# Six token lists in front of the attention loop, two inside it

**Profiler page.** One profiled execution on the slowest core, in us unless ns is written; L12 is line 12 of the kernel. 1 busy time (PEld: TensorE's weight loads), 2 busy tenths in 40 slices (PEclk: granted clock), 3 DMA queues, 4 the chain that ended last, 5 costly groups with the idle time before them and its releaser, 6 DMA issues.

```text
span 494.7 us, 11107 instructions
## 1 busy us (share of the span) xinstructions
PE 413.6 (84%) x4052; PEld 201.4 (41%) x4053; DVE 396.2 (80%) x1063; ACT 316.3 (64%) x489; POOL 218.0 (44%) x301
## 2 busy tenths in 40 slices
PE   3676556789999999999999999999999864199882
PEld 3342452223333333433433343333333244199772
DVE  8788956859999999899879979999999754646551
ACT  2435200149888897788767868888888942068661
POOL 3200187653425368458528624544003000367775
PEclk9888655559999999999989989999999965579997
DMA  8032610001121211220120010010000031021210
GB/s 259 1 105 72 173 20 7 6 26 27 27 76 26 60 49 26 49 58 25 28 58 2 8 36 3 8 38 3 2 2 3 24 95 55 25 66 58 60 37 17
DMA packets 20438, 21.22 MB, mean 43 GB/s; under 512 B 5964, under 2 KB 16016, under 8 KB 20384
## 3 DMA queue, kind: packets, MB, share of 16 engines
q1 hardware_dynamic: 14928, 16.12, 11.3%
q0 software_dynamic: 5168, 4.00, 3.9%
q10 hardware_dynamic: 288, 0.39, 0.2%
HBM read 14.41 MB, written 7.27 MB: 44 GB/s over the span
## 4 chain that ended last, share of the span: by engine, by line
PE 53%; DVE 24%; POOL 8%; issue 8%; ACT 3%; DMA 3%; POOLq 0%; DVEq 0%; ACTq 0%
PE OP L1534 17%; PE ST L1516 16%; DVE tile_max L1091 11%; POOL G L579 4%; DVE PR L961 2%; PE OP L1543 2%; DMA KV<-rows_dram,owner 2%; POOL out L712 2%; PE ST L1666 2%; PE SC L1417 2%; PE SC L1655 2%; PE ST L1493 1%; PE SC L1471 1%; PE OP L1621 1%; PE SC L1469 1%
## 5 line engine op out<-in xcount | busy, mean ns | idle before, releaser
L1091 DVE TENSOR_REDUCE tile_max<-SC 128x1 f32<-128x410 f32 (+1 forms) x512 | 269.0, 576 | 28.6 <-PE SC L1469 26.1
L814 ACT ACTIVATE PR<-ST 128x1024 f32<-128x1024 f32 (+1 forms) x224 | 214.8, 961 | 31.6 <-PE ST L1516 29.0
L579 POOL DMA_INDIRECT G<-kv_dram,idx x104 | 107.2, 1031 | 135.1 <-ACT PR L814 74.3
L1534 PE MATMUL OP<-PR,VS 128*32 128x256 f32 x1536 | 124.5, 397 | 2.9 <-POOL VS L628 1.7
L1516 PE MATMUL ST<-QS,KT 51*128 51x512 bf16 (+1 forms) x416 | 122.2, 393 | 2.2 <-DMA QS<-MT 1.5
L1469 PE MATMUL SC<-KT,QS 48*128 48x410 bf16 x256 | 81.1, 360 | 2.5 <-ACT KT L774 1.0
L1516 PEld LDWEIGHTS ST<-QS,KT 51*128 51x128 bf16 (+1 forms) x416 | 29.8, 95 | 91.5 <-issue 63.7
L1534 PEld LDWEIGHTS OP<-PR,VS 128*32 128x32 f32 x1536 | 36.0, 110 | 37.3 <-ACT PR L814 22.6
L703 POOL DMA_INDIRECT KV<-rows_dram,owner x23 | 24.4, 1062 | 50.9 <-DVE owner L1297 44.2
L1471 PE MATMUL SC<-KT,QS 48*128 48x409 bf16 x128 | 45.4, 355 | 0.8 <-DVE tile_max L1091 0.3
L1473 PE MATMUL SC<-KT,QS 48*128 48x358 bf16 x128 | 43.1, 336 | 1.1 <-DVE tile_max L1091 1.1
(11 more groups left out here) (262 smaller groups left out, 543.1 us busy)
## 6 DMA issues: line engine op xcount, KB each, us to landing
kv_dram<-KV SPq DMA_DIRECT2D x4, 512.0 KB, 2.9
WE<-in_w_fc SPq DMA_DIRECT2D x8, 256.0 KB
WE<-in_w_proj SPq DMA_DIRECT2D x8, 256.0 KB
G<-kv_dram,idx POOLq DMA_INDIRECT x104, 2.4
q_parts_dram<-QP SPq DMA_DIRECT2D x3, 512.0 KB, 3.8
QS<-q_parts_dram SPq DMA_DIRECT2D x16, 96.0 KB
X<-in_x SPq DMA_DIRECT2D x4, 256.0 KB, 5.8
QS<-q_parts_dram SPq DMA_DIRECT2D x16, 64.0 KB
```

The source lines that it names most:

```text
L579: pool.indirect_dma_start(G[:, i % 2, slot_of(s), :], None, kv_dram, bass.IndirectOffsetOnAxis(ap=idx[:, i, s:s + 1].bitcast(U32), axis=0) ...
L814: nc.scalar.activation(PR[:, k, 0:cols], ST[:, (KSTEPS * n + k) % 2, 0:cols], ACT.Exp, scale=float(D) ** -0.5).then_inc(exp_done, 1)
L1091: v.tensor_reduce(tile_max[:, n % 2, at_col:at_col + 1], bank(RING_AT["unit", u])[:, 0:410 - f], AX.X, ALU.max).then_inc(s_reduced, 1)
L1534: last = mm(OP[32 * g:32 * g + 32, at_q:at_q + 256], VS[:, i % 2, tile, :], PR[:, k, 512 * e + at_q:512 * e + at_q + 256], start=first and ...
```

**Old kernel.**

| what | value |
|---|---|
| time, median of 3 runs | 495.38 us (495.0 to 495.52) |
| the profiled execution: its time / its span | 496.46 us / 494.7 us |
| busy: PE, DVE, ACT, POOL | 413.6, 396.2, 316.3, 218.0 us |
| chain that ended last, by engine | PE 53%, DVE 24%, POOL 8%, issue 8% |
| chain that ended last, the gathers (L579) | 4% |
| gathers of the loop's keys and values (L579) | 104, mean 1031 ns |
| index writes of the five lists in front (L1043), start | 58.69, 61.51, 64.56, 67.38, 70.43 us |
| granted TensorE clock, by fortieths of the span (12.4 us each), tenths | 9888655559999999999989989999999965579997 |

**Task.**

```python
_, top_idx = jax.lax.top_k(rs_t, k_keep)          # k_keep = int(2048 * 0.4)
keep = keep.at[..., top_idx].set(True)
sparse = jnp.where(keep[:, :, None, :], attn, NEG_INF)
w = jax.nn.softmax(sparse, axis=-1)
out = jnp.einsum('bhqk,bhkd->bhqd', w, v)
```

**Modification.**

`AHEAD`, the number of lists made in front of the loop, goes from 5 to 6. `LIST_BESIDE`, which was {11: 5, 15: 6, 19: 7} (chunk: list), becomes {15: 6, 19: 7}. The tiles `B0` (inside `WE`) and `B1`, which have one slot per list in front, grow by a slot each. For room in SBUF the small tile `TE`, used in the feed-forward, moves into `H1`.

```diff
-AHEAD = 5
+AHEAD = 6
 LIST_AFTER = 12
 LIST_BESIDE = {NQ * (i - 3) + 3: i for i in range(AHEAD, NP)}
...
-        TE = sb("TE", [P, SLOT_TILES, NE])
+        TE = H1[:, 0:SLOT_TILES * NE].rearrange("p (s e) -> p s e", e=NE)
```

**Forecast.** The prediction took TensorE to pace the loop. Removing a list there (-3.8 us) and the later loop start (+1.1 us) summed to -2.7 us, giving 492.7 us, range 490.6 to 494.4.

**After the run.** Faster: a run takes 0.74% less time than it did.

| | before | after |
|---|---|---|
| time, median of 6 runs | 495.36 us (494.6 to 497.31) | 491.85 us (489.95 to 492.74) |
| ratio after / before | | 0.9926, 95% interval 0.9901 to 0.9951 |
| span of the profiled execution | 494.7 us | 489.9 us |

By the ratio the kernel gained 3.7 us (0.74% of 495.36), with an interval of 2.4 to 4.9 us; the forecast was 2.7.

A forecast was written before the change was run, and what follows sets the result against it.

The forecast's parts named there:

- TensorE paces the loop, and a list in it costs 3.8 us: Attention loop: TensorE sets each chunk's time; one list there costs about 4.05 us, counted as 3.8 us gained by removal.
- GpSimd's three passes for the list are hidden: Attention loop: GpSimd's three passes for the sixth pair's list were claimed to add no time to the chunks.
- The loop's start slips by 1.0 to 1.3 us: In front: sixth list delays key preparation by 1.3 us and gathers by about 1.0; loop's start pays 1.0 to 1.3.
- the term of 1.1 us: The forecast sum's entry for the later loop start caused by the sixth list in front: +1.1 us.
- The later start holds the clock down, near 497.3 us: Loop's start, rival: TensorE's lower clock lasts about one more chunk, some 4.6 us, near 497.3 us; chance of slower 0.07.
- The tile moved into H1 costs nothing: Feed-forward's small tile placed in H1: claimed free, no time added, because H1 is long dead by then.

**Why the prediction was right, and where it was off.**

The time fell by 3.7 us by the ratio (3.5 by the medians), in the direction forecast and inside the range given (490.6 to 494.4 us); the size was forecast 2.7. The main cause is the list's work taken out of the saturated attention loop: over five chunks around it the loop took 49.12 us before and 44.77 and 44.73 us in two profiles after, that is 4.35 us less, while each of the eight chunks ahead of them differs by no more than 0.02 us. The loop has little room for such work: from 112 to 186 us of the kernel before, with no list there, TensorE was busy for 73.3 of 74 us and VectorE for 71.2.

- *TensorE paces the loop, and a list in it costs 3.8 us.* Right in kind, 0.55 us too small, and near by luck in part. The estimate came from three chunks; there the kernel gained 3.24 us, and the other 1.11 us lay in the chunk ahead of them and the one behind, of which it counted nothing. The 16 products hold TensorE for 2.04 us with 0.24 us of waiting in front, and the chunk with them took 10.85 us against 8.58 without. Cutting 15 of the 16 products, with everything around them kept, took 1.78 us from that chunk, so TensorE's own time is the largest part, not the places in the ring of banks. TensorE is not alone in pacing: the one-hot of 0.68 us on VectorE cost 0.61 us, as its chunk went from 9.18 to 8.57 us when it was moved in front. The last 0.81 us of the 4.35 lie in the last two of the five chunks and no run splits them. The list's second products (0.34 us and 0.24 of waiting) are gone from there, GpSimd's passes for the next list no longer hold VectorE steps (two before, for 1.50 and 0.60 us), and against that a wait for keys of 1.0 us came in.
- *GpSimd's three passes for the list are hidden.* This step failed. The kernel before shows an 8-column subtraction of VectorE, 0.16 us elsewhere, that took 1.58 us and ended with a GpSimd pass of 1.69 us that had started 0.13 us ahead of it. The step is the last of three that split a chunk's maxima for the small tile that ScalarE then copies for TensorE. With the tile that these passes make built in front by VectorE instead, and all else of the list left in the loop, the chunk went from 9.43 to 8.77 us: 0.66 us. It hangs on where the passes fall: in both profiles after, those of the next list held no such step. The Trainium skill, page "SBUF — State Buffer", section "Who interferes with whom", says that a VectorE instruction with two inputs in SBUF contends with a GpSimd instruction that reads SBUF; the trace agrees, 1.58 against 0.16 us. VectorE's maxima, which read PSUM, were not held: three took 1.55 us beside the next of the passes, five took 2.64 us just ahead of them.
- *The loop's start slips by 1.0 to 1.3 us.* The slip came, but most of it was not paid. Lists in front come out 2.82 and 3.05 us apart in turn and not every 3.05, so the sixth index came at 73.26 us and not at 73.5. Key preparation slipped by 1.06 us (72.31 to 73.37), and that fitted, as forecast, in TensorE's wait for the value tiles. The gathers were to be stretched by 1.0 us in two of them; one was, by 0.91 us, and the first weighting slipped by 0.74 us. By the third copy of the loop 0.23 us was left, because TensorE's clock rose after less of the work: in the microsecond from 110 us on the granted clock was 0.93 after and 0.74 before. In the second profile of the changed kernel the first weighting came at 103.00 us, 1.15 later than before, the clock was at 0.94 in the microsecond from 109 us on, and nothing of the slip was left (116.15 us against 116.16). So the term of 1.1 us measured 0.23 and -0.01 us. That is finer than one profile of the kernel before can tell: with five lists in front as before, and the sixth made nowhere, the loop came to that copy at 114.78 us.
- *The later start holds the clock down, near 497.3 us.* This did not happen; the clock rose within the same microsecond as before, or one earlier.
- *The tile moved into H1 costs nothing.* No run isolates it. It is used behind the loop; from the last copy to the end five profiles with the tile in H1 took 107.9 to 109.4 us, three without 108.8 to 109.2, so no price is to be seen beside the scatter.

With the terms as measured the sum is +0.23 - 0.01 - 4.35 = -4.13 us up to the end of those five chunks. The remaining loop and the end differ between two profiles of the same kernel after by 2.73 us (150.58 and 153.31) and 0.86 us (107.92 and 108.78), and between before and after by 0.21 and 0.88, so the timed 3.7 us is not split further. Part of the gain is also not had: in both profiles after, the transposes of the next pair's keys, in the fourth of the five chunks, waited about 1.0 us for GpSimd, which had itself waited 2.6 us behind its last gather for the rows to land instead of 1.3; what delayed them is open.

**What to carry to other kernels.**

In a loop where two engines are near full, as here, work "beside" it was paid at nearly its full length on each of them, and on a third engine too where its passes held a small step that the loop waits for: look for one instruction whose duration jumps (0.16 to 1.58 us), not only for busy shares. The same work in front was done in gaps between waits; its cost by these profiles was 0.23 us or nothing, which is within the scatter of that stretch. Time such moves by the distance of one instruction that comes once per chunk; totals of the same kernel varied by 2.8 us over 6 executions and by 6.5 us over 25, chunk distances, where the clock did not fall, by 0.05 between two profiles.

**What the hardware showed beside.**

The granted clock of TensorE fell after a list's products in some executions and not in others. These are stretches of the kernel before, around the sixth list (first two) and the seventh. The columns are length, TensorE's busy time and matmuls, granted clock (1.00 is 2.4 GHz), DMA share and GB/s:

```profile
205.00:207.60 2.60, 2.36 (x19) 1.00 0.08 12
207.60:209.00 1.40, 1.40 (x21) 1.00 0.65 187
...
244.70:247.30 2.60, 2.36 (x19) 0.95 0.04 6
247.30:248.80 1.50, 1.50 (x13) 0.50 0.55 177
```

The work in front of it is the same: 0.24 us of idling and 16 products of 64 columns. After the sixth list the clock stayed at 2.4 GHz, after the seventh it fell to 1.2 GHz for some 3 us, and the chunk took 12.23 us instead of 10.85. In the second profile of the changed kernel the clock stayed down for some 7 us there and the chunk took 13.55 us; in the run that made only one of the sixth list's 16 products, the seventh list's chunk took 10.86 us. Over the eight profiles, 21 chunks hold 16 such products: 15 took 12.1 us or more, the other six 10.85 to 10.87. A fall so costs 1.3 to 2.7 us. What decides whether it comes is open. Falls account for nearly all of the 2.73 us by which the rest of the loop differs between the two profiles of the changed kernel: 1.17 us lie in that chunk (13.55 against 12.38) and 1.50 us in a later one (10.71 against 9.21), in which the granted clock was down to 0.53 and no products of a list stood in front.

Whether a gather on GpSimd is stretched beside VectorE's passes in front hung on hundredths of a microsecond. In the run that built the sixth list's two one-hot tiles in front and left its products in the loop, the gathers began 0.25 us later, and the third and fourth took this (GpSimd's timeline):

```profile
63.04 0.99 POOL L580 DMA_INDIRECT G<-kv_dram,idx  x1 [0.30 <-issue]
64.34 1.30 POOL L580 DMA_INDIRECT G<-kv_dram,idx  x1 [0.31 <-issue]
```

The third took 1.90 us in the kernel after, where it began 0.06 us behind a VectorE pass (62.79 and 62.73); here it began 0.01 us behind (63.04 and 63.03) and took 0.99. What decides it is not shown beyond these starts. Over all 26 gathers in front that run's total was 27.2 us against 29.2 in the kernel after, although VectorE did the same six lists' passes beside them. The Trainium skill, page "SBUF — State Buffer", section "Who interferes with whom", reports a probe in which `tensor_tensor` of VectorE did not stall a DMA issued by GpSimd. Here the gather at 68.65 us, beside two such passes, took 1.91 us (the next one started later by as much), and the one at the same place before, with VectorE idle, 1.00; the two differ, and the measurement decides.
